# The last part's two layer normalisations on GpSimd in place of VectorE, in a re-drawn order of steps

## The chip, the cores and the metric

The kernel runs on one core of a Trainium2 chip. Each engine of the core runs its own list of instructions, and they meet through semaphores: TensorE (PE; its weight loads are listed apart as PEld), VectorE (DVE), ScalarE (ACT), GpSimd (POOL), and SyncE (SP), which issues DMAs. The metric is the device time of one execution in microseconds, the median of several.

## The reference

The input is x, 16 batches of 128 tokens of 128 features, and a context of 77 rows for each batch, all float32. In outline:

```
x = x + autocorr(norm(x), ctx)                   # the search part
x = x + local_layers(norm(x))                    # two layers, 8 heads, window 64, gated feed-forward
x = x + cross(norm(x), ctx)                      # the last part, first half
x = x + bit_linear(silu(conv3(bit_linear(norm(x), w1))), w2)   # the last part, second half

norm(x) = (x - mean) / sqrt(var + 1e-5)          # over the 128 features
cross(z, c):
    c2s = softmax(Qc(z) Ks(c)^T) Vs(c)
    s2c = interpolate(softmax(Qs(c) Kc(z)^T) Vc(z))
    g = sigmoid([c2s, s2c] Wg + bg);  return g * c2s + (1 - g) * s2c
bit_linear(x, w): x is rounded to 8 bits by its row's largest magnitude, w to -1, 0, 1
```

So the last part has two of these normalisations: one ahead of `cross`, and one ahead of the quantised feed-forward.

## The kernel before, in words

The 16 batches run in four groups of four (NG, NB). For each group there are about 250 *steps* with short names: those of the search part (`sst sct sxn spk stx spq sco sdw hank vprime agg`), of the two attention layers (`norm yT pq pk pv ss rot tq tk scores sm nm pT o wo`), of the gated feed-forward (`hs xn hT gu down`), and of the last part (`z_moments zn zT qc ks vs qs kc vc s1 s2 p1 p2 p1T c2s a s2c g mix mixT quant dT hc h hq hqT ffn`). In the last part a group is worked on in chunks: groups 0 and 1 whole, groups 2 and 3 in two chunks of two batches (CHUNKS, L148).

What is done when is set by one table, the string ORDER (L155): 1,000 words such as `zn.3.0`, step, group and further indices. Every engine walks the whole table from the start and does its own share of each step, if it has one (a dictionary `work` at the end of each engine's block). So the table fixes the order on each engine; across engines only semaphores hold. The eight PSUM banks are handed out in the table's order too (`bank_uses`), and a step that needs a bank waits until its former use is over. SyncE's loads and stores hang on steps as well.

The steps that matter here, by engine:

- A layer normalisation takes four pieces of work. VectorE computes mean and variance and adds the epsilon (`moments`, L963 to L969). GpSimd raises that to the power -0.5 (`deviation`, L734). VectorE subtracts the mean and multiplies, one instruction for each batch (`normalise`, L976). TensorE then transposes the result. In the last part this happens twice: after the local layers (moments in the step `z_moments`, normalisation in the step `zn`, `cross_tokens`, transposes in `zT`) and after the attention over the context (moments at the end of `mixT`, L1164 and following; normalisation at the head of `quant`, in `quantised_tokens`, then the largest magnitude of a row, L1182).
- Both write the buffer `zn`; the means are in `fmeanvar`, the powers in `frstd`.
- The search part's first steps on TensorE: `sct` transforms the context of a group (L1417), ScalarE copies it (L1255), and `spk` projects it (L1435, L1440). `sxn` on VectorE normalises a group's tokens (L834), four instructions.
- The local attention: `pq`, `pk`, `pv` project queries, keys and values (L1486). ScalarE squares (L1277), VectorE sums the squares (`ss`, L1021), GpSimd makes inverse norms from them (L743, L744), VectorE multiplies with the rotary tables (`rot`, L1036, L1039, L1044), and GpSimd multiplies by the inverse norm (L755); the result, `qk`, is turned by TensorE (`tq`, `tk`, L1478). The softmax of the scores ends with a product on GpSimd (`nm`, L765).
- The last part: `s1` and `s2` are scores; VectorE takes their row maxima (`largest_scores`, L1127), ScalarE the exponentials (`exponentials`, L1341), VectorE divides by the sums (`p1`, `p2`, L1140 to L1142), TensorE turns (`p1T`) and applies (`a`), ScalarE copies (L1322). `mix` is VectorE's gated sum of the two outputs (L1152, L1154). `quant` rounds the rows, `hc` is the first quantised product with the convolution (VectorE's share L1199, L1201), `h` its transposes with ScalarE's SiLU (L1369), `hq` VectorE's rounding of the hidden rows (L1207 to L1214), `hqT` their transposes with a copy (L1363), `ffn` the last product and VectorE's sum (L1219).
- ScalarE works from one table of functions at a time; between exponentials and SiLU it loads another (ACT_TABLE_LOAD).
- `warm` steps (L1709, L1710) are products on zeros that occupy TensorE during the first loads.

A normalisation of the last part is written so before:

```
def last_deviations(name):
    return lambda g, c: deviation(g, (name, c), fvar_ready, fvareps, frstd, frstd_ready, *CHUNKS[g][c])
```

Of the kernel before, what the change touches and what calls it, by code (L numbers as in the profile page):

```python
# [139 lines left out]
def row_array(i):  # L140
# [22 lines left out]
    pT.0.0.0 agg.1 pT.0.0.1 nm.0.1.1 sct.2 tq.0.2 pv.0.2 ss.0.3.1 o.0.0 pT.0.1.0 norm.1.0 sst.2 tq.0.3 wo.0.0
    yT.1.0.0 scores.0.2 pT.0.1.1 rot.0.3.1 norm.1.1 pq.1.0 pk.1.0 o.0.1 sm.0.2.0 ss.1.0.0 pk.1.1 tk.0.3 w1g.0
    rot.1.0.0 nm.0.2.0 ss.1.0.1 wo.0.1 sm.0.2.1 vprime.2 tq.1.0 scores.0.3 rot.1.0.1 pv.0.3 sm.0.3.0 hs.0.0.0
    nm.0.2.1 pT.0.2.0 sm.0.3.1 magnitudes.0 xn.0.0.0 nm.0.3.0 pq.1.1 spk.2 rounding.0 hT.0.0.0 tk.1.0 pT.0.2.1
    gu.0.0.0.0 ss.1.1.0 gu.0.0.0.1 o.0.2 gu.0.0.0.2 nm.0.3.1 sxn.2 pT.0.3.0 scores.1.0 rot.1.1.0 down.0.0.0 ss.1.1.1
    pT.0.3.1 stx.2 rot.1.1.1 o.0.3 yT.0.1.0 sm.1.0.0 wo.0.2 wo.0.3 pq.0.4 sm.1.0.1 hs.0.0.1 ss.0.4.0 xn.0.0.1 spq.2
    pk.0.4 rot.0.4.0 hT.0.0.1 pq.0.5 ss.0.4.1 gu.0.0.1.0 gu.0.0.1.1 gu.0.0.1.2 nm.1.0.0 tq.1.1 sco.2 nm.1.0.1 pv.1.0
    down.0.0.1 tk.1.1 rot.0.4.1 ss.0.5.0 pk.0.5 pv.1.1 ss.0.5.1 pT.1.0.0 yT.0.1.1 yT.1.0.1 pT.1.0.1 scores.1.1 sdw.2  # L170
    sct.3 pq.1.2 taps.0 sm.1.1.0 tq.0.4 o.1.0 rot.0.5.0 sm.1.1.1 nm.1.1.0 pv.0.4 hank.2 tk.0.4 ss.1.2.0 sst.3 pk.1.2
    rot.0.5.1 pq.1.3 ss.1.2.1 nm.1.1.1 spk.3 scores.0.4 tq.0.5 sm.0.4.0 pk.1.3 stx.3 sxn.3 rot.1.2.0 tk.0.5 pv.0.5
    pT.1.1.0 pT.1.1.1 scores.0.5 sm.0.4.1 o.1.1 tq.1.2 nm.0.4.0 rot.1.2.1 ss.1.3.0 pT.0.4.0 sm.0.5.0 nm.0.4.1
    sm.0.5.1 ss.1.3.1 rot.1.3.0 pq.0.6 wo.1.0 wo.1.1 nm.0.5.0 pk.0.6 hs.1.0.0 pT.0.4.1 nm.0.5.1 tk.1.2 pv.1.2
    scores.1.2 rot.1.3.1 xn.1.0.0 tq.1.3 hT.1.0.0 sm.1.2.0 ss.0.6.0 pv.1.3 rot.0.6.0 nm.1.2.0 o.0.4 pq.0.7 ss.0.6.1
    gu.1.0.0.0 gu.1.0.0.1 ss.0.7.0 gu.1.0.0.2 pT.0.5.0 tk.1.3 sm.1.2.1 pT.0.5.1 wo.0.4 scores.1.3 rot.0.6.1 nm.1.2.1
    agg.2 tq.0.6 o.0.5 pv.0.6 sm.1.3.0 wo.0.5 pk.0.7 sm.1.3.1 pT.1.2.0 norm.2.0 hs.0.1.0 down.1.0.0 ss.0.7.1 pv.0.7
    rot.0.7.0 xn.0.1.0 yT.1.1.0 nm.1.3.0 spq.3 rot.0.7.1 yT.2.0.0 vprime.3 pT.1.2.1 tk.0.6 nm.1.3.1 ss.2.0.0 pq.2.0
    o.1.2 pq.2.1 rot.2.0.0 pT.1.3.0 ss.2.0.1 pk.2.0 rot.2.0.1 tk.0.7 pT.1.3.1 scores.0.6 tq.0.7 sm.0.6.0 ss.2.1.0
    sm.0.6.1 wo.1.2 hT.0.1.0 vs.0.0 nm.0.6.0 scores.0.7 o.1.3 rot.2.1.0 sm.0.7.0 sco.3 pq.1.4 pk.2.1 nm.0.6.1 wo.1.3  # L180
    tk.2.0 pv.2.0 ss.2.1.1 pT.0.6.0 ks.0.0 ss.1.4.0 tq.2.0 sm.0.7.1 hs.1.0.1 nm.0.7.0 rot.2.1.1 pk.1.4 pT.0.6.1
    xn.1.0.1 gu.0.1.0.0 gu.0.1.0.1 o.0.6 hT.1.0.1 ss.1.4.1 rot.1.4.0 gu.0.1.0.2 nm.0.7.1 scores.2.0 gu.1.0.1.0
    tq.2.1 rot.1.4.1 gu.1.0.1.1 gu.1.0.1.2 pT.0.7.0 ss.1.5.0 tq.1.4 pq.1.5 pT.0.7.1 tk.2.1 sm.2.0.0 down.0.1.0
    sm.2.0.1 down.1.0.1 nm.2.0.0 wo.0.6 o.0.7 scores.2.1 pv.2.1 pk.1.5 pT.2.0.0 pv.1.4 sdw.3 sm.2.1.0 nm.2.0.1
    rot.1.5.0 ss.1.5.1 yT.1.1.1 wo.0.7 pv.1.5 tk.1.4 norm.2.1 rot.1.5.1 yT.2.0.1 pT.2.0.1 qs.0.0 sm.2.1.1 hs.0.1.1
    scores.1.4 nm.2.1.0 pq.2.2 sm.1.4.0 nm.2.1.1 tq.1.5 o.2.0 pT.2.1.0 pq.2.3 ss.2.2.0 pk.2.2 rot.2.2.0 xn.0.1.1
    tk.1.5 pT.2.1.1 pv.2.2 sm.1.4.1 scores.1.5 o.2.1 ss.2.2.1 nm.1.4.0 rot.2.2.1 sm.1.5.0 wo.2.0 hT.0.1.1 pq.1.6
    sm.1.5.1 wo.2.1 nm.1.4.1 pv.2.3 nm.1.5.0 ss.2.3.0 hs.2.0.0 rot.2.3.0 gu.0.1.1.0 gu.0.1.1.1 pT.1.4.0 pq.1.7
    xn.2.0.0 gu.0.1.1.2 pk.2.3 ss.2.3.1 ss.1.6.0 tk.2.2 tq.2.2 hT.2.0.0 rot.2.3.1 down.0.1.1 pT.1.4.1 gu.2.0.0.0
    z_moments.0.0 gu.2.0.0.1 gu.2.0.0.2 tq.2.3 scores.2.2 sm.2.2.0 zn.0.0 nm.1.5.1 rot.1.6.0 o.1.4 pT.1.5.0 pk.1.6  # L190
    pv.1.6 pT.1.5.1 ss.1.6.1 rot.1.6.1 zT.0.0 pk.1.7 nm.2.2.0 tk.2.3 o.1.5 sm.2.2.1 wo.1.4 agg.3 qc.0.0 ss.1.7.0
    wo.1.5 nm.2.2.1 scores.2.3 hank.3 norm.3.0 pv.1.7 tq.1.6 sm.2.3.0 down.2.0.0 kc.0.0 yT.2.1.0 yT.3.0.0 sm.2.3.1
# [1571 lines left out]
```

How the kernel before makes its waits and increments, by code:

```python
    def wait(self, eng, g, n):  # L333
        eng.wait_ge(self.sem, self.at[(g, n)] * self.step)
# [8 lines left out]
    def link(self, eng, ins):  # L343
        self.n += 1
        ins.then_inc(self.sem, 1)
        eng.wait_ge(self.sem, self.n)
# [11 lines left out]
    def wait_for(self, pe, g, free=None, read=()):  # L358
        need = {}
        for name, more in [(name, 2) for name in read] + ([(free, 1)] if free is not None else []):
            k, n = BANK_AT[(g, name)]
            need[k] = max(need.get(k, 0), n + more)
        for k, n in need.items():
            pe.wait_ge(self.freed[k], n)
# [5 lines left out]
    def wait_read(self, eng, g, name):  # L371
        k, n = BANK_AT[(g, name)]
        eng.wait_ge(self.freed[k], n + 2)
# [1 line left out]
    def wait_filled(self, eng, g, name):  # L376
        k, n = BANK_AT[(g, name)]
        eng.wait_ge(self.filled[k], n + 1)
# [268 lines left out]
            def load_delays(g):  # L648
                if g:
                    banks.wait_read(sp, g - 1, "agg")
                else:
                    sp.wait_ge(pool_set, 1)
                sp.wait_ge(stored[g], 16)
                hank_loaded.raised_by(sp.dma_start(
                    hank[0:S, :, :], bass.AP(delays.tensor, g * (NB * 2 * T) + T - S, [[1, S], [2 * T, NB], [1, T]])))
# [54 lines left out]
        @block.gpsimd  # L711
# [6 lines left out]
            pool.memset(ones[:, :], 1.0)  # L718
            pool.memset(hank[:, :, :], 1.0)
            pool.memset(gel[:, 2, :], 1.0)
            pool.memset(yT[:, :, :], 0.0).then_inc(pool_set, 1)
            pool.wait_ge(pool_set, 1)
            rsteps = Chain(sem("rotary_pool_steps"))
```

## Time and profile before

| | |
|---|---|
| median of three runs | 527.35 us (525.64 to 527.47) |
| the profiled execution | 529.08 us, of which the span of the trace is 527.3 us |
| TensorE, busy | 488.3 us (93%) |
| VectorE, busy | 448.2 us (85%) |
| ScalarE, busy | 381.6 us (72%) |
| GpSimd, busy | 300.0 us (57%) |
| mean granted clock of TensorE | 0.953 |
| instructions in the trace | 10,762 |

The busy time of an engine counts its work, not its register and semaphore instructions; shares are of the span. The granted clock is the share of full speed that TensorE was given, from 0.5 to 1. The span is some 2 us shorter than the execution, since starting and ending lie outside the trace. The rows that matter are in a section of their own below, in groups; a row of a timeline has its start, its length, the engine, the line, the operation, the tensors written and read with their shapes, how many instructions it stands for, and in brackets the idle time before it with what ended it.

### The profile page before, as it was taken

The numbers are of one execution on the slowest core, as the hardware profiler recorded it, in microseconds if no ns is written. First come the engines' busy times: TensorE is split into PE (matmuls) and PEld (weight loads), VectorE is DVE, ScalarE is ACT, GpSimd is POOL, SyncE is SP. The second block draws the span as 40 slices with busy tenths as digits, with TensorE's granted clock in tenths as the row PEclk, the third lists the DMA queues.
The fourth block names the chain that finished last, engine by engine and source line by source line (L and its number), as shares of the span: only waits on it lengthen the run. The fifth ranks groups of instructions, "written<-read, shape, count | busy, mean of one in ns | idle before, by whom it ended". The sixth has DMA issues, their size and how long they took to land.

```text
span 527.3 us, 10762 instructions
## 1 busy us (share of the span) xinstructions
PE 488.3 (93%) x3518; PEld 361.1 (68%) x3520; DVE 448.2 (85%) x1253; ACT 381.6 (72%) x1073; POOL 300.0 (57%) x320
## 2 busy tenths in 40 slices
...
DMA packets 10882, 11.29 MB, mean 21 GB/s; under 512 B 535, under 2 KB 9931, under 8 KB 10700
## 3 DMA queue, kind: packets, MB, share of 16 engines
...
q10 hardware_dynamic: 751, 0.81, 0.6%
...
## 4 chain that ended last, share of the span: by engine, by line
PE 60%; DVE 21%; ACT 8%; POOL 5%; issue 4%; DMA 1%; DVEq 0%; POOLq 0%; ACTq 0%
PE bank L1486 19%; PE bank L1478 11%; PE bank L1495 8%; PE bank L1552 5%; PE bank L1570 5%; PE bank L1603 4%; POOL rnorm L744 2%; DVE hconv L1201 2%; POOL qk L755 2%; PE bank L1547 2%; DVE hconv L1199 2%; PE bank L1440 1%; ACT prob L1292 1%; PE bank L1590 1%; PE bank L1435 1%
## 5 line engine op out<-in xcount | busy, mean ns | idle before, releaser
L744 POOL TENSOR_TENSOR rnorm<-ssqc,minus_half 128x8 f32<-128x8 f32 x64 | 108.1, 1689 | 5.3
L1486 PE MATMUL bank<-late_weights,yT 128*128 128x512 f32 x192 | 99.5, 614 | 0.2
L1292 ACT ACTIVATE prob<-bank,nmax 128x128 f32<-128x128 f32 x256 | 90.7, 383 | 7.4 <-DVE nmax L1050 7.1
L755 POOL TENSOR_TENSOR qk<-t_cos,rnorm 128x512 f32<-128x512 f32 x64 | 66.6, 1042 | 42.5 <-issue 37.7
L765 POOL TENSOR_TENSOR prob<-prob,rinv 128x512 f32<-128x512 f32 x64 | 67.1, 1052 | 21.0 <-DVE rinv L1058 21.0
L1292 ACT ACTIVATION_READ_ACCUMULATOR prob<-bank,nmax 128x1 f32 x256 | 57.0, 223 | 0.0
L1277 ACT ACTIVATE sq<-bank 128x512 f32<-128x512 f32 x64 | 38.5, 616 | 12.7 <-PE bank L1486 11.6
L1044 DVE TENSOR_TENSOR t_cos<-t_cos,t_sin 128x512 f32<-128x512 f32 x64 | 45.8, 715 | 2.2
L1603 PE MATMUL bank<-zT,w1g 128*128 128x256 f32 (+1 forms) x192 | 46.6, 381 | 0.1
L1050 DVE TENSOR_REDUCE nmax<-bank 128x4 f32<-128x512 f32 x64 | 43.1, 678 | 3.9 <-PE bank L1552 3.8
L1021 DVE TENSOR_REDUCE ssq<-sq 128x8 f32<-128x512 f32 x64 | 42.8, 674 | 2.3 <-ACT sq L1277 2.1
L1255 ACT ACTIVATE probT<-bank 128x512 f32<-128x512 f32 x64 | 38.6, 620 | 7.2 <-PE bank L1478 7.1
L1039 DVE TENSOR_TENSOR t_sin<-bank,rope 128x512 f32<-128x512 f32 x64 | 43.5, 679 | 0.0
L1036 DVE TENSOR_TENSOR t_cos<-bank,rope 128x512 f32<-128x512 f32 x64 | 43.4, 678 | 0.0
L1478 PE MATMUL bank<-cst,qk 128*128 128x128 f32 x256 | 39.3, 278 | 3.6 <-POOL qk L755 3.2
L1478 PEld LDWEIGHTS bank<-cst,qk 128*128 128x128 f32 x256 | 30.7, 143 | 17.1 <-issue 8.5
L1486 PEld LDWEIGHTS bank<-late_weights,yT 128*128 128x128 f32 x192 | 31.1, 193 | 13.5 <-issue 11.7
L1478 PE MATMUL bank<-cst,prob 128*128 128x128 f32 x256 | 38.0, 276 | 0.8 <-POOL prob L765 0.8
L1603 PEld LDWEIGHTS bank<-zT,w1g 128*128 128x128 f32 (+1 forms) x192 | 32.5, 178 | 8.4 <-issue 2.2
L1478 PEld LDWEIGHTS bank<-cst,prob 128*128 128x128 f32 x256 | 30.3, 142 | 11.2 <-issue 7.7
L1552 PE MATMUL bank<-kT,qT 64*128 64x128 f32 x512 | 37.2, 285 | 0.0
L1552 PEld LDWEIGHTS bank<-kT,qT 64*128 64x128 f32 x512 | 31.1, 187 | 7.3 <-issue 7.3
...
## 6 DMA issues: line engine op xcount, KB each, us to landing
...
```

Source lines behind the costliest of these rows:

```text
L744: rnorm_ready.raised_by(pool.tensor_tensor(rnorm[:, p, heads], ssqc[:, p, heads], minus_half[:, 0:HEADS], ALU.pow))
L755: qk_ready.raised_by(pool.tensor_tensor(qk[:, p, part, :].rearrange("p (h d) -> p h d", h=HEADS), t_cos[:, p, part, :].rearrange("p (h d) ...
L765: prob_ready.raised_by(pool.tensor_tensor(prob[:, p, s, :, :], prob[:, p, s, :, :], rinv[:, p, HALF * s:HALF * s + HALF].unsqueeze(2).to_b ...
L1036: dve.tensor_tensor(t_cos[:, p, part, :].rearrange("p (h d) -> p h d", d=DH), u[:, :].rearrange("p (h d) -> p h d", d=DH), cos, ALU.mult)
L1039: ins = dve.tensor_tensor(t_sin[:, p, part, :].rearrange("p (h c d) -> p h c d", c=2, d=DH // 2), u[:, :].rearrange("p (h c d) -> p h c d" ...
L1044: sum_ready.raised_by(dve.tensor_tensor(t_cos[:, p, part, :], t_cos[:, p, part, :], t_sin[:, p, part, :], ALU.add))
L1050: nmax_ready.raised_by(dve.tensor_reduce(nmax[:, ATTN_AT[(g, i)] % 2, HALF * s:HALF * s + HALF], banks.of(g, ("sim", i, s))[:, :].rearrang ...
L1292: ins = act.activation(prob[:, p, s, h, :], banks.of(g, ("sim", i, s))[:, h * 128:h * 128 + 128], ACT.Exp, bias=nmax[:, p, HALF * s + h:HA ...
L1478: ins = pe.transpose(u[0:rows, n * width:(n + 1) * width], part, (ident if idn is None else idn)[0:width, 0:width])
L1486: ins = pe.matmul(bk.of(g, name)[0:rows, 0:cols], lhsT, rhs, start=(n == 0), stop=(n == len(pairs) - 1))
L1552: ins = pe.matmul(banks.of(g, name)[:, h * 128:h * 128 + 128], qT[64 * s:64 * s + 64, p, h, :], kT[64 * s:64 * s + 64, p, h, :], start=Fal ...
L1603: ins = pe.matmul(banks.of(g, name)[0:HT[j], 256 * n:256 * n + 256], w1g[:, l, at:at + HT[j]], tokens, start=True, stop=True)
```

## The change

The step `zn` goes out of the table. GpSimd, once it has raised a chunk's variances to the power -0.5, waits for its own result and normalises the chunk itself, one instruction for each batch, for both normalisations of the last part and all groups; the last of a chunk's instructions raises `z_ready`. VectorE's `cross_tokens` is dropped, and `quantised_tokens` waits for `z_ready` where it normalised. TensorE's `zT` waits for the same signal under the name of `z_moments`. Counted on the engines: 32 instructions leave VectorE and 32 come to GpSimd.

```
-         "fin": "z_moments zn zT qc ks vs qs kc vc s1 s2 p1 p2 p1T c2s a s2c g mix mixT quant dT hc h hq hqT ffn"}
+         "fin": "z_moments zT qc ks vs qs kc vc s1 s2 p1 p2 p1T c2s a s2c g mix mixT quant dT hc h hq hqT ffn"}
...
-    warm.0.23 norm.0.1 yT.0.0.0 warm.0.24 vprime.1 sst.1 ss.0.0.0 pq.0.0 yT.0.0.1 rot.0.0.0 pq.0.1 sxn.1 pk.0.0
+    warm.0.23 norm.0.1 yT.0.0.0 warm.0.24 sct.1 sst.1 spk.1 ss.0.0.0 sxn.1 pq.0.0 rot.0.0.0 pk.0.0 ss.0.0.1 ss.0.1.0
...
-            def last_deviations(name):
-                return lambda g, c: deviation(g, (name, c), fvar_ready, fvareps, frstd, frstd_ready, *CHUNKS[g][c])
+            def last_normalised(name, src):
+
+                def normalise(g, c):
+                    deviation(g, (name, c), fvar_ready, fvareps, frstd, frstd_ready, *CHUNKS[g][c])
+                    frstd_ready.wait(pool, g, (name, c))
+                    for b in batches_of(g, c):
+                        last = pool.tensor_scalar(zn[:, b, :], src[:, b, :], fmeanvar[:, b, 0:1], frstd[:, b:b + 1],
+                                                  ALU.subtract, ALU.mult)
+                    z_ready.raised_by(last)
+                return normalise
...
-                "z_moments": last_deviations("z_moments"), "s2c": difference, "mixT": last_deviations("mixT")}
+                "z_moments": last_normalised("z_moments", x2), "s2c": difference, "mixT": last_normalised("mixT", x3)}
...
-            def cross_tokens(g, c):
-                z_ready.raised_by(normalise(g, ("z_moments", c), lambda b: x2[:, b, :], zn, fmeanvar, frstd, frstd_ready,
-                                            batches_of(g, c)))
...
-                fsteps.link(dve, normalise(g, ("mixT", c), lambda b: x3[:, b, :], zn, fmeanvar, frstd, frstd_ready,
-                                           batches_of(g, c)))
-
+                z_ready.wait(dve, g, ("mixT", c))
...
-                z_ready.wait(pe, g, ("zn", c))
+                z_ready.wait(pe, g, ("z_moments", c))
```

The table itself is drawn anew from the 44th word on, with 994 words in place of 1,000. SyncE's order is the same in both. ScalarE loads its table of functions 32 times in place of 31. Three places show how steps have moved; line numbers behind the table are a few higher in the changed kernel (L1417 is L1419, L1486 is L1488, L976 is L984, L1341 is L1343).

**TensorE at the opening, the first group's first projections.** Before (`cst,y` are the transposes of the normalised tokens, `wvo,ctxT` the context values `vprime` of the next group, `late_weights,yT` the projections `pq`, `pk`, `pv`):

```order
L1709 MATMUL bank<-silb 128x512
L1710 MATMUL bank<-silb 128x512
L1495 MATMUL bank<-wvo,ctxT 77x128 x4
L1486 MATMUL bank<-late_weights,yT 128x512
L1478 MATMUL bank<-cst,y 128x128 x2
L1486 MATMUL bank<-late_weights,yT 128x512 x2
L1417 MATMUL bank<-cst,cross 128x128 x4
L1435 MATMUL bank<-corr_rows 128x512
L1440 MATMUL bank<-early_weights,gated 128x128 x4
L1486 MATMUL bank<-late_weights,yT 128x512
L1478 MATMUL bank<-cst,qk 128x128 x4
```

After:

```order
L1711 MATMUL bank<-silb 128x512
L1712 MATMUL bank<-silb 128x512
L1419 MATMUL bank<-cst,cross 128x128 x4
L1437 MATMUL bank<-corr_rows 128x512
L1442 MATMUL bank<-early_weights,gated 128x128 x4
L1488 MATMUL bank<-late_weights,yT 128x512 x2
L1480 MATMUL bank<-cst,y 128x128 x2
L1488 MATMUL bank<-late_weights,yT 128x512 x2
L1428 MATMUL bank<-cst,attn 128x128 x4
L1488 MATMUL bank<-late_weights,yT 128x512
L1437 MATMUL bank<-corr_rows 128x512
L1442 MATMUL bank<-early_weights,gated 128x128 x4
```

The next group's context transform and its projection (`cst,cross`, `early_weights,gated`) stand ahead of the first projection, the context values are gone from this place, and the next group's token transform (`cst,attn`) with its projection comes before the first turn of a rotated half (`cst,qk`, the last row before).

**VectorE at the first quantisation of group 2** (`xn` is the feed-forward normalisation, `fvareps` the last step of the moments, `gel` the gated hidden product, the rows from L1182 or L1184 on the rounding). Before:

```order
L969 TENSOR_SCALAR hvareps<-hmeanvar 128x2
L976 TENSOR_SCALAR xn<-bank,hmeanvar,hrstd 128x128 x2
L1164 TENSOR_TENSOR x<-bank,x 128x256
L963 BN_STATS fstats<-x 128x6 x2
L965 MEMSET pause 128x1
L967 BN_AGGR fmeanvar<-fstats 128x2 x2
L969 TENSOR_SCALAR fvareps<-fmeanvar 128x2
L1092 SCALAR_TENSOR_TENSOR gel<-bank,early_weights,gel 128x256 x2
L976 TENSOR_SCALAR zn<-x,fmeanvar,frstd 128x128 x2
L1182 TENSOR_REDUCE amax<-zn 128x2
```

After:

```order
L977 TENSOR_SCALAR hvareps<-hmeanvar 128x2
L1156 SCALAR_TENSOR_TENSOR gated<-gated 128x2x128
L1158 SCALAR_TENSOR_TENSOR gated<-gated 128x2x128
L984 TENSOR_SCALAR xn<-bank,hmeanvar,hrstd 128x128 x2
L1100 SCALAR_TENSOR_TENSOR gel<-bank,early_weights,gel 128x256 x2
L1168 TENSOR_TENSOR x<-bank,x 128x256
L971 BN_STATS fstats<-x 128x6 x2
L973 MEMSET pause 128x1
L975 BN_AGGR fmeanvar<-fstats 128x2 x2
L977 TENSOR_SCALAR fvareps<-fmeanvar 128x2
L1100 SCALAR_TENSOR_TENSOR gel<-bank,early_weights,gel 85x256
L1184 TENSOR_REDUCE amax<-zn 128x2
```

The pair of normalisations is gone; two gated sums (`gated<-gated`) stand between the feed-forward variance and its normalisation, and one gated product instead of two between the last variance and the maximum.

**ScalarE around the last exponentials** (group 3; `gated<-bank` at L1369 or L1371 is the SiLU of hidden rows, `attn<-bank,nm` the exponentials, the copies of L1322 or L1324 what TensorE waits for next). Before:

```order
L1369 ACTIVATE gated<-bank 128x512
L1341 ACT_TABLE_LOAD
L1341 ACTIVATE attn<-bank,nm 128x77 x4
L1341 ACTIVATE attn<-bank,nm 77x128 x4
L1363 ACTIVATE silT<-bank 128x512
L1369 ACT_TABLE_LOAD
L1369 ACTIVATE gated<-bank 128x512
L1322 ACTIVATE cross<-bank 128x256
L1322 ACTIVATE attn<-bank 77x256
```

After:

```order
L1365 ACTIVATE silT<-bank 128x512
L1371 ACTIVATE gated<-bank 128x512
L1343 ACT_TABLE_LOAD
L1343 ACTIVATE attn<-bank,nm 128x77 x2
L1343 ACTIVATE attn<-bank,nm 77x128 x2
L1343 ACTIVATE attn<-bank,nm 128x77 x2
L1365 ACTIVATE silT<-bank 128x512
L1324 ACTIVATE cross<-bank 128x256
L1324 ACTIVATE attn<-bank 77x256
L1343 ACTIVATE attn<-bank,nm 77x128 x2
```

The last SiLU of group 2 stands ahead of the exponentials, no table is loaded between the exponentials and the copies, and the last two exponentials come behind the copies.

## Rows read from the trace of the kernel before

**Rows 1.** Page, part 1: busy time of each engine, share of the span, instructions.

```profile
PE 488.3 (93%) x3518; PEld 361.1 (68%) x3520; DVE 448.2 (85%) x1253; ACT 381.6 (72%) x1073; POOL 300.0 (57%) x320
```

**Rows 2.** Windows: stretch, its length, busy time by engine, granted clock, DMA.

```profile
100.00:450.00 350.00, 344.18 (x2649) 257.19 (x2648) 309.58 (x813) 296.52 (x864) 240.55 (x249) 1.00 0.02 5
456.30:480.80 24.50, 18.93 (x117) 15.27 (x116) 23.16 (x80) 15.45 (x34) 2.65 (x4) 1.00 0.00 1
485.00:494.00 9.00, 7.51 (x34) 6.25 (x32) 5.75 (x19) 3.79 (x10) 0.72 (x1) 0.50 0.06 17
51.00:54.00 3.00, 3.00 (x8) 1.11 (x8) 2.57 (x10) 2.04 (x10) 2.75 (x3) 0.52 0.00 0
```

**Rows 3.** Timeline at 51 us (start, length, instruction, [idle before]); page, part 5.

```profile
50.93 1.00 PE L1478 MATMUL bank<-cst,qk 128*128 128x128 f32 x4 [2.29 <-POOL qk L755]
...
L1478 PE MATMUL bank<-cst,qk 128*128 128x128 f32 x256 | 39.3, 278 | 3.6 <-POOL qk L755 3.2
```

**Rows 4.** Groups by line, then three lines' own view (min/median/max ns, first, last).

```profile
L976 DVE TENSOR_SCALAR zn<-x,fmeanvar,frstd 128x128 f32<-128x128 f32 x32 | 9.2, 339 | 0.9 <-POOL frstd L734 0.8
...
L743 POOL TENSOR_SCALAR ssqc<-ssq x64: 234/241/725, 35.9 to 420.1; 128x8 f32<-128x8 f32 x64
L774 POOL TENSOR_TENSOR xs<-x,y x8: 724/727/735, 97.0 to 398.8; 128x256 f32<-128x256 f32 x8
L755 POOL TENSOR_TENSOR qk<-t_cos,rnorm x64: 1035/1042/1045, 37.9 to 425.7; 128x512 f32<-128x512 f32 x64
```

**Rows 5.** VectorE's timeline towards the end.

```profile
454.00 0.73 DVE L976 TENSOR_SCALAR xn<-bank,hmeanvar,hrstd 128x128 f32<-128x128 f32 x2 [0.81 <-POOL hrstd L734]
...
456.36 0.88 DVE L1092 SCALAR_TENSOR_TENSOR gel<-bank,early_weights,gel 128x256 f32<-128x256 f32 x2 [0.28 <-ACT gel L1311]
457.15 0.60 DVE L976 TENSOR_SCALAR zn<-x,fmeanvar,frstd 128x128 f32<-128x128 f32 x2
...
459.56 0.42 DVE L1152 SCALAR_TENSOR_TENSOR gated<-gated 128x256 f32<-128x256 f32 x1
...
480.77 1.20 DVE L1127 TENSOR_REDUCE nm<-bank 128x2 f32<-128x154 f32 x4
...
482.67 0.68 DVE L1207 TENSOR_REDUCE amax<-gated 128x1 f32<-128x512 f32 x1
...
484.87 0.42 DVE L1140 TENSOR_REDUCE amax<-attn 77x2 f32<-77x256 f32 x1
```

**Rows 6.** GpSimd's timeline, the power of group 3's first chunk.

```profile
496.52 0.70 POOL L734 TENSOR_TENSOR frstd<-fvareps,minus_half 128x2 f32<-128x2 f32 x1 [5.06 <-DVE fvareps L969]
```

**Rows 7.** ScalarE's timeline behind the last exponentials.

```profile
483.78 1.28 ACT L1369 ACT_TABLE_LOAD   x1
485.08 0.60 ACT L1369 ACTIVATE gated<-bank 128x512 f32<-128x512 f32 x1
...
507.66 0.60 ACT L1369 ACTIVATE gated<-bank 128x512 f32<-128x512 f32 x1 [4.07 <-PE bank L1478]
```

**Rows 8.** TensorE's timeline in the same place.

```profile
482.81 0.44 PE L1478 MATMUL bank<-cst,attn 128*77 128x128 f32 x2 [0.60 <-DVE attn L1142]
...
486.26 1.22 PE L1495 MATMUL bank<-attn 77*128 77x128 f32 x4 [0.88 <-ACT attn L1322]
```

**Rows 9.** Timelines of the opening: TensorE, VectorE, GpSimd.

```profile
31.64 1.04 PE L1495 MATMUL bank<-wvo,ctxT 128*77 128x128 f32 x8
32.52 1.02 PE L1486 MATMUL bank<-late_weights,yT 128*128 128x512 f32 x2
...
37.35 1.16 PE L1440 MATMUL bank<-early_weights,gated 128*128 128x128 f32 x8
...
35.30 0.68 DVE L1036 TENSOR_TENSOR t_cos<-bank,rope 128x512 f32<-128x512 f32 x1
...
37.23 1.84 DVE L834 TENSOR_SCALAR attn<-attn,search_moments,search_rstd 128x128 f32<-128x128 f32 x4
...
37.95 1.04 POOL L755 TENSOR_TENSOR qk<-t_cos,rnorm 128x512 f32<-128x512 f32 x1
```

More of the change, by code:

```diff
@@ L163 @@
[L163 to L192, printed above, removed]
```

122 lines of the change are left out of this document (76 added, 46 removed).

## Prediction

> **What bounds the kernel now.** I read the page first, then the busy time by stretch, then what each engine waited for, then the two ends of the span instruction by instruction. On the page TensorE is busy 488.3 us, 93% of the span [rows 1]: a reader should take from it that the whole rest is some 39 us, and ask where it lies. The stretches answer [rows 2]. From 100 to 450 us TensorE is busy 344.18 of 350 us, so whatever is moved there is worth 5.8 us at the very most; VectorE has 309.58 us of work in it, GpSimd 240.55. TensorE has idle time only at the two ends. At the opening it waits 2.29 us for the fourth rotated half (qk) of GpSimd, most of the 3.2 us that it waits for rotated halves in the whole span [rows 3], and right behind that wait the granted clock of 51 to 54 us is 0.52, the lower level of 1.2 GHz for nearly all of it [rows 2]. At the end, from 456.3 to 480.8 us, VectorE is busy 23.16 of 24.5 us and TensorE 18.93 [rows 2]: there VectorE is the bound. Behind it the last group's attention over the context is a chain through all engines, at the lower clock again (0.50 from 485 to 494 us).
>
> The profiled execution took 529.08 us, with a span of 527.3; the three plain runs have a median of 527.35. I work out differences on the trace and take them off 527.35; off 529.08 they would give 1.73 more.
>
> **The change, part by part.**
>
> *The normalisations.* 32 VectorE instructions go, 9.2 us in all, 339 ns the mean [rows 4], and 32 on GpSimd come. The trace has no GpSimd instruction of this shape. Nearest from below is its one-input instruction of 8 elements a partition, 241 ns; from above its two-input sum of 256 elements, 727 ns, and the two-input product of 512 elements, 1,042 ns [rows 4]. From 256 to 512 elements it rises by 315 ns, 1.23 ns an element; 241 + 120 x 1.23 = 389 ns, an estimate. I take 0.39 us (bounds 0.24 and 0.73), nearer to the lower row, because the added instruction has one tensor input and 128 elements: a pair is 0.8 us, the four of an unsplit group 1.6 us, all 32 are 12.5 us. The Trainium skill's page GPSIMD Engine Reference, section 4.1 Engine selection, says that GpSimd is about twice as slow as VectorE with two inputs and near line rate with one. At twice VectorE's 339 ns an instruction would take 0.68 us, an estimate from that page, and the sum below would be some 1.2 us smaller, since VectorE waits for two of the pairs; at VectorE's own 0.34 it would be 0.2 us larger. No row here times the one-input case at this size.
>
> *Groups 0 and 1 and the first chunk of group 2.* These 18 instructions (7.0 us on GpSimd, 6.1 us off VectorE) lie between 100 and 450 us. TensorE is full there, so VectorE's relief is hidden: nothing. What it costs if GpSimd's own time is not covered is the second rival.
>
> *VectorE's last stretch.* Four pairs leave it, 0.60 us each (the first at 457.15) [rows 5]. The second pair of group 2 and both of group 3 have other VectorE work between variance and use in the changed order for longer than GpSimd needs (0.70 for the power [rows 6], 0.8 for the pair, 0.1 between): they simply go, 3 x 0.55 = 1.6 us. The first pair of group 2 does not: today 0.28 of waiting, two gated products (0.88) and the pair (0.60) lie between variance and maximum [rows 5]; now 0.70 + 0.8 + 0.2 = 1.7 us of GpSimd do, the same length, but one product of 0.44 has been moved elsewhere: 0.4 us lost. Against that, the feed-forward normalisation at 454.00 has 0.81 us of waiting for GpSimd's power in front of it, and the changed order puts two gated sums (0.42 each, as at 459.56) into that wait: 0.8 us won [rows 5]. Together -2.0.
>
> *ScalarE's table and the quantised hidden rows.* Now ScalarE loads a table (1.28 us) and does a SiLU (0.60, until 485.68) between the last exponentials and the two copies that let TensorE go on at 486.26, 0.6 later, after 0.88 us of waiting [rows 7, 8]. The changed order has that SiLU ahead of the exponentials; the load behind them is then needed only at 507.66, where ScalarE sat idle for 4.07 us [rows 7]. In exchange VectorE quantises one more set of hidden rows (482.67 to 484.87, 2.20 us) before the first maximum of these scores, now at 480.77 [rows 5]. So that maximum comes at 480.77 - 2.0 + 2.2 = 481.0. From it to the end of the transposes it is 2.48 us now (482.81 + 0.44 [rows 8]) with four maxima in it (1.20 [rows 5]), of which the changed order needs two first: 1.9 to 2.5, I take 2.0. With the copies TensorE goes on at 481.0 + 2.0 + 0.6 = 483.6 in place of 486.26: -2.7 us, with VectorE's -2.0 already in it.
>
> *The last two chunks.* For the first of them GpSimd's power ends at 497.22 [rows 6], and VectorE's pair follows at once; now GpSimd's pair follows, 0.1 + 0.8 for 0.6: +0.3. For the second, eight convolution steps stand between variance and use both before and after, longer than 0.70 + 0.9: the pair goes, -0.6. The last output product is cut in two around the last transpose; I leave that out. End of the program: -2.7 + 0.3 - 0.6 = -3.0 us.
>
> *The opening.* In the changed order TensorE does the transform and projection of the next group's context before the first query projection, and VectorE normalises that group's tokens before the first rotation. From the durations of now [rows 9]: transform and projection are eight passes each (1.16) from 31.64, with a ScalarE pass between them (0.60, as the SiLU of rows 7), to 34.6; query 1.0, its squares 0.6, their sums 0.68 give 36.9; the token normalisation 1.84 gives 38.7; the rotation (35.30 to 37.23) 1.93 gives 40.6; GpSimd's product 1.04 gives 41.7, against 39.0 now. The first half is 2.7 us later. But TensorE has more to do meanwhile: two value projections, a key projection (each as long as a query) and another transform stand ahead of the turn that is waited for now, over 4 us, so the 2.29 us wait is filled. New waits are 0 to 2.4: 0.60 for ScalarE's pass, and up to 1.84, since VectorE comes to the spectrum product that TensorE now meets early only after that normalisation. I take 1.7, because nothing hides the first and something the second: -2.29 + 1.7 = -0.6. With the wait I expect the lower clock of 51 to 54 us to go, which cost 3.0 x 0.48 = 1.4 us. Opening: -2.0 us; bounds +2.7, if the late first half passes to TensorE whole, and -3.7, if no new wait shows.
>
> *Middle.* The table is re-drawn everywhere; what TensorE can gain is 5.8 us, what it can lose no row bounds. I take 0.
>
> Sum: -3.0 - 2.0 = -5.0; 527.35 - 5.0 = **522.4 us** (524.1 for an execution like the profiled one).
>
> **Rivals.**
>
> *The opening gives nothing back (22%).* The 2.7 us of the late first half pass to TensorE, and only the end is won: -0.3, 527.0 us, or 525 with half of it. For it: VectorE is busy 2.57 of 3 us behind the wait [rows 2]. Against: the work listed above.
>
> 4 of these 22% are another mechanism: while GpSimd runs the end's 12 added instructions, VectorE's two-input ones stand still, 12 x 0.39 = 4.7 us back, 527.1 us. The trace speaks against it: GpSimd's 64 products of 512 elements lie between 1,035 and 1,045 ns [rows 4], beside a VectorE that is busy 88% of the time [rows 2]. The Trainium skill's page GPSIMD Engine Reference, section 1 Specifications, says that GpSimd shares its SBUF interface with VectorE and contends with instructions of two SBUF inputs; by that rule those products would scatter, and they don't.
>
> *GpSimd's queue (22%, slower).* The 18 instructions in the middle stand in the queue in front of rotated halves and normalised probabilities, for which TensorE waits. At the upper bound they are 18 x 0.73 = 13.1 us, in blocks of up to 2.9 us behind a power of over 0.70. TensorE waits only 3.2 us for rotated halves now [rows 3], so there is cover; but 2.9 us is nearly three products. Once more than 7.6 of the 13.1 us show on TensorE, the change is slower by over 0.5% net; if 12 show, 534.4; at 10, 527.35 - 5.0 + 10 = 532.4, which I take.
>
> *The clock stays up (14%).* If the shorter waits of the end also keep the clock at its upper level from 485 to 494 us, half of the 7.51 us of TensorE work there [rows 2] goes, 3.8: 518.6 us. Against: its waits there are mostly on other engines, which do not get faster.
>
> **How the numbers follow.** Forecast 42%, its own range 520 to 525. What a measurement of this kernel can tell from no change is about 0.5%, 2.6 us. Faster: 42 + 14 = 56%. Same: 22%. Slower: 22%. For 8 in 10 the range goes from 516.5 (the clock case with an opening that meets no new wait) to 531, which leaves out the upper half of the queue case and little at the low end.
>
> **What would show it.** Right: TensorE's wait at 51 us gone and a granted clock near 1.0 behind it; the added GpSimd instructions near 0.4 us; TensorE going on behind the last exponentials sooner, by about 2.7 us counted from the end of the middle; VectorE waiting about 1 us for GpSimd before the first maximum of groups 2 and 3. Wrong: GpSimd instructions above 0.7 us with TensorE's waits for qk well above 3.2 us; TensorE busy under 340 of 350 us in the middle; the first rotated half later than 42 us with an idle TensorE behind it.

## The result and the profile after

The changed kernel takes **533.39 us** (median of 4 runs, 531.28 to 535.0) against 526.5 us for the kernel before (4 runs, the three shown earlier among them): a ratio of 1.0119, 95% interval 1.0087 to 1.015. It is slower by 1.2%; forecast were 522.4 us and a range of 516.5 to 531. The profiled execution took 534.33 us with a span of 532.5; the sections below compare it with the one of before (529.08 and 527.3).

A lower clock is not the reason: the mean granted clock of its four runs is 0.954 to 0.972, that of the kernel before, over all its executions beside the experiments, 0.949 to 0.969. Along with its clock the time of the unchanged kernel itself goes from 525.2 us (0.966) to 531.6 us (0.949), so a difference of 2 us between two single executions says little.

The windows of the changed kernel over the same stretches, with two more at the end (stretch, length, busy time by engine with the instructions counted, granted clock, DMA):

```profile
100.00:450.00 350.00, 339.62 (x2607) 252.47 (x2606) 308.48 (x773) 293.54 (x853) 258.91 (x266) 1.00 0.02 6
...
51.00:54.00 3.00, 2.92 (x35) 2.60 (x35) 2.86 (x8) 1.41 (x3) 1.91 (x2) 1.00 0.03 7
485.00:494.00 9.00, 6.91 (x62) 5.92 (x60) 8.15 (x28) 7.91 (x20) 0.00 (x0) 1.00 0.01 2
```

Against [rows 2]: from 100 to 450 us TensorE is busy 339.62 us where it was busy 344.18, at the same full clock. That is 4.6 us of work that was not done there, in the stretch for which the prediction had put nothing. The clock is at its upper level at 51 us, as forecast, and also from 485 to 494 us, where it was at 0.50 before.

The added instructions, by their line (first the spread min/median/max in ns, then who waited for them, us and times):

```profile
L794 POOL TENSOR_SCALAR zn<-x,fmeanvar,frstd x32: 791/799/1132, 236.4 to 508.9; 128x128 f32<-128x128 f32 x32
...
  DVE amax L1184: 10.6, 5
  ACT znT L1324: 1.0, 2
  PEld bank L1480: 1.0, 1
  PE bank L1480: 0.8, 1
```

A GpSimd normalisation takes 0.80 us, not 0.39, and lies above the upper bound of 0.73 too. All 32 are 26.2 us in place of the 9.2 that VectorE needed [rows 4]. What waited for them is above all VectorE, 10.6 us in five places; TensorE waited for them once, 0.8 us. VectorE's five places are these, from its timeline:

```profile
282.61 0.69 DVE L1184 TENSOR_REDUCE amax<-zn 128x4 f32<-128x512 f32 x1 [3.42 <-POOL zn L794]
...
384.93 0.69 DVE L1184 TENSOR_REDUCE amax<-zn 128x4 f32<-128x512 f32 x1 [2.58 <-POOL zn L794]
...
464.14 0.42 DVE L1184 TENSOR_REDUCE amax<-zn 128x2 f32<-128x256 f32 x1 [2.12 <-POOL zn L794]
...
471.74 0.42 DVE L1184 TENSOR_REDUCE amax<-zn 128x2 f32<-128x256 f32 x1 [0.77 <-POOL zn L794]
...
502.30 0.42 DVE L1184 TENSOR_REDUCE amax<-zn 128x2 f32<-128x256 f32 x1 [1.73 <-POOL zn L794]
```

All are the second normalisation, in front of the quantisation; the first two, 6.0 us, lie in the stretch where TensorE is full. How such a wait reaches TensorE is seen around the first one, on all engines:

```profile
278.31 1.01 POOL L734 TENSOR_TENSOR frstd<-fvareps,minus_half 128x4 f32<-128x4 f32 x1 [1.16 <-DVE fvareps L977]
...
279.42 3.15 POOL L794 TENSOR_SCALAR zn<-x,fmeanvar,frstd 128x128 f32<-128x128 f32 x4
282.54 0.72 POOL L734 TENSOR_TENSOR hrstd<-hvareps,minus_half 128x2 f32<-128x2 f32 x1
...
283.23 1.04 POOL L765 TENSOR_TENSOR prob<-prob,rinv 128x512 f32<-128x512 f32 x1
284.33 0.66 PE L1480 MATMUL bank<-cst,prob 128*128 128x128 f32 x4 [1.62 <-POOL prob L765]
...
287.11 1.10 PE L1488 MATMUL bank<-late_weights,yT 128*128 128x512 f32 x2 [1.24 <-DVE xn L984]
```

GpSimd is busy with power and four normalisations from 278.31 to 282.57. Behind them in its queue stand a feed-forward power, asked for at 279.1, and a softmax product whose inverse sums were there at 279.2. VectorE stands still for 3.42 us with the feed-forward normalisation queued behind its wait. So TensorE waits twice, 1.62 us for the product and 1.24 us for VectorE.

All that TensorE waits for from 100 to 450 us is 9.8 us (before: 5.5). The lines on GpSimd and VectorE (in all, times, longest):

```profile
PE bank L1480 <- POOL prob L765: 3.0, 3, 1.6
PE bank L1480 <- DVE gated L1192: 2.0, 1, 2.0
PE bank L1480 <- POOL qk L755: 1.4, 2, 1.1
PE bank L1488 <- DVE xn L984: 1.2, 1, 1.2
...
PE bank L1480 <- POOL zn L794: 0.8, 1, 0.8
```

So 5.2 us are waits for GpSimd, most of them for softmax products and rotated halves, and 3.2 us are waits for VectorE, right behind its own two waits (`gated` at 387.90 us is the quantised rows behind the second).

### The profile page after: what moved, and what is told of

It is laid out like the page before. It is cut to its first block, busy times and chain, and to the rows that moved or that the text cites. A ratio compares the mean times of both kernels' runs of the same rounds, so it can differ in the third digit from the quotient of the medians.

```text
span 532.5 us, 10768 instructions
## 1 busy us (share of the span) xinstructions
PE 484.2 (91%) x3518; PEld 356.8 (67%) x3520; DVE 448.6 (84%) x1221; ACT 384.3 (72%) x1074; POOL 330.3 (62%) x352
## 4 chain that ended last, share of the span: by engine, by line
PE 54%; DVE 26%; POOL 9%; issue 5%; ACT 3%; DMA 1%; DVEq 0%; POOLq 0%; ACTq 0%
PE bank L1488 18%; PE bank L1480 9%; PE bank L1497 7%; PE bank L1605 6%; PE bank L1554 4%; PE bank L1572 4%; POOL zn L794 3%; POOL rnorm L744 2%; DVE t_cos L1044 2%; DVE t_sin L1047 2%; DVE ssq L1029 2%; DVE hconv L1203 2%; DVE hconv L1201 1%; PE bank L1549 1%; DVE t_cos L1052 1%
## 5 line engine op out<-in xcount | busy, mean ns | idle before, releaser
L744 POOL TENSOR_TENSOR rnorm<-ssqc,minus_half 128x8 f32<-128x8 f32 x64 | 109.5, 1711 | 5.3
L1488 PE MATMUL bank<-late_weights,yT 128*128 128x512 f32 x192 | 98.1, 609 | 2.2 <-DVE xn L984 1.2
L1052 DVE TENSOR_TENSOR t_cos<-t_cos,t_sin 128x512 f32<-128x512 f32 x64 | 53.1, 830 | 2.2
L1605 PE MATMUL bank<-zT,w1g 128*128 128x256 f32 (+1 forms) x192 | 48.1, 388 | 0.0
L1488 PEld LDWEIGHTS bank<-late_weights,yT 128*128 128x128 f32 x192 | 31.1, 191 | 15.7 <-issue 12.3
L1480 PE MATMUL bank<-cst,qk 128*128 128x128 f32 x256 | 38.2, 274 | 1.5 <-POOL qk L755 1.4
L743 POOL TENSOR_SCALAR ssqc<-ssq 128x8 f32<-128x8 f32 x64 | 18.7, 292 | 29.8 <-DVE ssq L1029 29.8
```

What stands on the lines that cost most here:

```text
L744: rnorm_ready.raised_by(pool.tensor_tensor(rnorm[:, p, heads], ssqc[:, p, heads], minus_half[:, 0:HEADS], ALU.pow))
L1052: sum_ready.raised_by(dve.tensor_tensor(t_cos[:, p, part, :], t_cos[:, p, part, :], t_sin[:, p, part, :], ALU.add))
L1480: ins = pe.transpose(u[0:rows, n * width:(n + 1) * width], part, (ident if idn is None else idn)[0:width, 0:width])
L1488: ins = pe.matmul(bk.of(g, name)[0:rows, 0:cols], lhsT, rhs, start=(n == 0), stop=(n == len(pairs) - 1))
L1605: ins = pe.matmul(banks.of(g, name)[0:HT[j], 256 * n:256 * n + 256], w1g[:, l, at:at + HT[j]], tokens, start=True, stop=True)
```

## The experiments

Two theories were tried. **A**: the GpSimd instructions are the cost, by their length and by those who wait for them. **B**: the re-drawn order is the cost. For B spoke that VectorE's sum of two SBUF tensors (`rot`) has grown (groups by line before, and page of the changed kernel, part 5; busy us in all, mean ns):

```profile
L1044 DVE TENSOR_TENSOR t_cos<-t_cos,t_sin 128x512 f32<-128x512 f32 x64 | 45.8, 715 | 2.2
...
L1052 DVE TENSOR_TENSOR t_cos<-t_cos,t_sin 128x512 f32<-128x512 f32 x64 | 53.1, 830 | 2.2
```

**1. Old order, GpSimd normalises.** The changed code with the old table less its six `zn` words.

```
-ORDER = (994 words as re-drawn)
+ORDER = (the 1,000 words of before, without zn.0.0 zn.1.0 zn.2.0 zn.2.1 zn.3.0 zn.3.1)
```

> The order of the kernel before, with the six zn words dropped and both normalisations on GpSimd as in the change. Theory A (the added GpSimd instructions are the cost: 800 ns each in the changed kernel instead of 0.39 us, with 10.6 us of VectorE waiting for them): about as slow as the changed kernel, 531 to 535 us, with VectorE's wait for zn at 8 us or more. Theory B (the re-drawn order is the cost: in it VectorE's sum of two SBUF tensors meets GpSimd's products in 17 places instead of 5 and is stretched to 1.0 to 1.5 us): 526 to 529 us, with the sum's mean near 715 ns.

Measured: 537.07 us, ratio 1.0195 (1.016 to 1.023). The sum's mean is 740 ns. B's range is far off, and the cost is there without the new order: 10.4 us above the kernel before. But the time lies above A's range too, and the waits are not those of A:

```profile
PE bank L1479 <- POOL zn L793: 3.0, 2, 2.5
...
DVE amax L1183 <- POOL zn L793: 2.8, 3, 1.3
```

VectorE waits 2.8 us for the normalisations, not 8 or more; TensorE waits 3.0 us for them itself. So the GpSimd instructions cost time in either order, but whom they hold up depends on the order.

**2. New order, VectorE normalises.** The code of before with the re-drawn table and `zn` right in front of each `zT`.

```
+    ... zn.0.0 zT.0.0 ... zn.1.0 zT.1.0 ... zn.2.0 zT.2.0 ... zn.3.1 zT.3.1 ...
```

> The re-drawn order with a zn word put back in front of every zT, and both normalisations on VectorE as before. Theory A: as fast as the kernel before or faster, 522 to 527 us, since the order's own gains at the end stay. Theory B: 530 to 534 us, with the mean of VectorE's two-tensor sum near 830 ns as in the changed kernel.

Measured: 541.22 us, ratio 1.0273 (1.0228 to 1.0318), the slowest of all and above the ranges of both theories. By itself that would speak for B, but the trace names another cause, one of this experiment's own (TensorE's waits):

```profile
PE bank L1477 <- DVE zn L975: 11.2, 5, 3.4
```

TensorE waits 11.2 us for these normalisations: right in front of `zT` they come too late on VectorE's list. The sum's mean is 750 ns here, so B's sign is missing too. The experiment was repeated with another place for `zn` (5).

**3. Forms of the GpSimd instruction**, in four of the twelve places.

```
-    pool.tensor_scalar(zn[:, b, :], src[:, b, :], fmeanvar[:, b, 0:1], frstd[:, b:b + 1], ALU.subtract, ALU.mult)
+    # by place, in short: (src, 0.01, 1.01, subtract, mult) | (src, frstd, None, mult) | (src, 1.01, None, mult) | all four batches, 0.01, 1.01
```

> The changed kernel, with other forms of GpSimd's normalisation in four places: two constants in place of the two values a row (group 0, second normalisation), one value a row and one operation (group 1, first), four batches in one instruction with two constants (group 1, second), one constant (group 2, first). These leave mean or deviation out. If the per-row values make the instruction dear, those with constants take about 0.39 us for 128 elements and 0.9 us for 512; if it is the two operations, those with one operation are near half of 0.80 us; if it is a price per element, all 128-element forms stay at 0.8 us and the 512-element one is at 2.5 us or more.

Measured: 528.52 us (one run). GpSimd's groups by form (busy us in all, mean ns):

```profile
L801 POOL TENSOR_SCALAR zn<-x,fmeanvar,frstd 128x128 f32<-128x128 f32 x16 | 12.9, 814 | 0.7
L804 POOL TENSOR_SCALAR zn<-x,frstd 128x128 f32<-128x128 f32 x4 | 2.7, 692 | 0.1
L806 POOL TENSOR_SCALAR zn<-x 128x128 f32<-128x128 f32 x4 | 2.5, 646 | 0.1
L808 POOL TENSOR_SCALAR zn<-x 128x128 f32<-128x128 f32 x4 | 2.1, 538 | 0.2
L798 POOL TENSOR_SCALAR zn<-x 128x512 f32<-128x512 f32 x1 | 1.9, 1933 | 0.1
```

With two constants, 128 elements take 646 ns and 512 take 1,933: (1,933 - 646) / 384 = 3.35 ns an element. None of the three cases came as expected: the price is a mixture. Most of it goes by the element, at nearly three times the 1.23 ns of the two-tensor rows [rows 4]; some 217 of the 646 ns are left over. The second operation adds 108 ns (646 - 538), and values by the row in place of constants some 150. GpSimd spends 22.1 us on normalising here, 4.1 less than in the changed kernel, and the one run is 4.9 us shorter than the changed kernel's median.

**4. The second normalisation back on VectorE.**

```
...
+                "z_moments": last_normalised("z_moments", x2), "s2c": difference, "mixT": last_deviations("mixT")}
...
-    z_ready.wait(dve, g, ("mixT", c))
+    fsteps.link(dve, normalise(g, ("mixT", c), lambda b: x3[:, b, :], zn, fmeanvar, frstd, frstd_ready, batches_of(g, c)))
```

> The changed kernel, with the second normalisation (in front of the quantisation) back on VectorE, in the same place of its order, and only the first on GpSimd. Theory A (GpSimd's dear instructions and the waits for them are the cost): VectorE's 10.6 us of waiting for zn goes, 5.4 us of its own normalising come back, and GpSimd has 13 us less: 526 to 530 us. Theory B (the re-drawn order is the cost): 531 to 535 us.

Measured: 528.54 us, ratio 1.003 (0.9997 to 1.0063), 4.9 us below the changed kernel. The sum's mean is still 829 ns, as long as in the changed kernel: the stretched sums that spoke for B remain, and the time goes back by 4.9 us, of the 7.8 that experiment 5 gives for the change.

**5. The order alone**, as 2, with `zn` half way between `z_moments` and `zT`.

```
...
+    z_moments.0.0 scores.2.2 o.1.4 ss.1.6.1 tq.2.3 ss.1.7.0 zn.0.0 sm.2.2.0 nm.1.5.1 pk.1.7 rot.1.6.0 down.2.0.0 zT.0.0
...
```

> The re-drawn order with both normalisations on VectorE, like the second experiment, but with each zn word half way between z_moments and zT, not right in front of zT. Theory A: TensorE's 11.2 us of waiting for zn mostly goes, and the time falls to 524 to 530 us. Theory B: the order itself is slow, 532 to 541 us.

Measured: 525.58 us, ratio 0.9978 (0.9951 to 1.0005). B falls: the re-drawn order is no slower than the old one, 1 us faster if anything. With experiment 2 it shows that a place 5 to 16 words later costs 15.6 us. The change on top of this order, GpSimd for VectorE, costs 533.39 - 525.58 = 7.8 us (7.4 by the ratios). TensorE's window from 100 to 450 us is full again, and of its waits there, 4.2 us in all, none is for GpSimd (window; then the lines on VectorE):

```profile
100.00:450.00 350.00, 345.27 (x2682) 259.68 (x2681) 314.02 (x819) 298.85 (x868) 240.07 (x249) 1.00 0.02 6
...
PE bank L1477 <- DVE t_sin L1038: 1.0, 1, 1.0
...
PE bank L1485 <- DVE xn L975: 0.7, 1, 0.7
...
PE bank L1477 <- DVE gated L1189: 0.5, 1, 0.5
```

**6. Two products of two tensors** in place of the instructions with values by the row; the same places, the same engine, one instruction a pass for a whole chunk.

```
-    for b in batches_of(g, c):
-        last = pool.tensor_scalar(zn[:, b, :], src[:, b, :], fmeanvar[:, b, 0:1], frstd[:, b:b + 1], ALU.subtract, ALU.mult)
+    rsteps.link(pool, pool.tensor_tensor(zn[:, a:b, :], src[:, a:b, :], fmeanvar[:, a:b, 0:1].to_broadcast([128, b - a, 128]), ALU.subtract))
+    frstd_ready.wait(pool, g, (name, c))
+    z_ready.raised_by(pool.tensor_tensor(zn[:, a:b, :], zn[:, a:b, :], frstd[:, a:b].unsqueeze(2).to_broadcast([128, b - a, 128]), ALU.mult))
```

> The changed kernel, with GpSimd's normalisation of a chunk as two products of two tensors over the whole chunk (a difference with the mean spread over the row, a product with the deviation). By the rows of its products, 4 batches take 2 x 1.04 us in place of 3.24, two batches 2 x 0.73 in place of 1.6: 26.2 us become 20. Theory A, by the third experiment's measure (5 us of time for 4 us of GpSimd): 527 to 530 us. If GpSimd's two-tensor instructions stretch VectorE's as the sums show, this is given back: 532 us or more.

Measured: 526.19 us, ratio 0.9997 (0.9976 to 1.0017), **7.2 us below the changed kernel**, by the form and the number of GpSimd's instructions (the difference also need not wait for the power). GpSimd's groups:

```profile
L796 POOL TENSOR_TENSOR zn<-zn,frstd 128x256 f32<-128x256 f32 x8 | 5.0, 619 | 0.6
L793 POOL TENSOR_TENSOR zn<-x,fmeanvar 128x256 f32<-128x256 f32 x8 | 4.9, 612 | 0.0
L793 POOL TENSOR_TENSOR zn<-x,fmeanvar 128x512 f32<-128x512 f32 x4 | 4.2, 1042 | 0.0
L796 POOL TENSOR_TENSOR zn<-zn,frstd 128x512 f32<-128x512 f32 x4 | 4.2, 1039 | 0.3
```

That is 18.3 us instead of 26.2: two passes of the cheap form are shorter than one of the dear form. TensorE's window from 100 to 450 us holds 343.87 us of work. VectorE still waits 7.2 us for the normalisations, in five places; what fell most is what TensorE waits for GpSimd in that window, from 5.2 to 0.8 us, while its waits for VectorE fell from 3.2 to 2.6. So in this stretch GpSimd's shorter queue gave back more than VectorE's shorter waits did.

**7. Only the covered pairs on GpSimd**: four pairs for which VectorE had no wait in the changed kernel.

```
+ON_POOL = {(2, ("z_moments", 1)), (3, ("z_moments", 0)), (3, ("z_moments", 1)), (3, ("mixT", 1))}
```

> The re-drawn order with VectorE normalising (as in the fifth experiment), but the four pairs that VectorE did not wait for in the changed kernel on GpSimd: the first normalisation of group 2's second chunk and of both chunks of group 3, and the second normalisation of the last chunk. Theory A with the prediction's own step (covered pairs simply go from VectorE's stretch, 0.55 us each): 525.6 - 2.2 = 523.4 us, and faster than the kernel before. If GpSimd's instructions cost also where VectorE has other work (a shared port, a late TensorE): 526 us or more.

Measured: 525.12 us, ratio **0.9948 (0.9924 to 0.9971)**: faster than both kernels, the lowest ratio of the study. Against experiment 5 it is 0.5 us by the medians and 1.6 by the ratios, not 2.2, and the two intervals overlap, so the gain of the four pairs by themselves isn't shown.

**8. The new opening alone.**

```
+ORDER = first 95 words as re-drawn, then those of before that are left
```

> The first 95 words of the re-drawn order, up to the second group's first normalisation, then the order of the kernel before for the rest; both normalisations on VectorE. The prediction's step on the opening: 2.0 us below the kernel before, 524.7 us (bounds -3.7 and +2.7). The rival, that the opening gives nothing back: 526.5 to 527 us.

Measured: 534.04 us, ratio 1.0107 (1.0073 to 1.014). Neither case came. The longest new wait is at the seam (TensorE's timeline):

```profile
73.14 1.56 PE L1569 MATMUL bank<-probT,vx 128*64 128x128 f32 x16 [3.65 <-issue]
```

TensorE waits 3.65 us at 73 us, presumably because the old rest does not fit what the new start leaves; that this is the whole loss isn't shown. The experiment says nothing of the opening inside its own order.

**9 and 10. The new end alone**, from step `p1.2.0` (449 us) on, with the change's GpSimd normalisations (9) and with VectorE's (10).

```
+ORDER = words of before up to p1.2.0, then those as re-drawn that are left
+ON_POOL = {second normalisation of groups 2 and 3, first of (2, 1), (3, 0), (3, 1)}   # 9; empty in 10
```

> The order of the kernel before up to its step p1.2.0 (at about 449 us), then the rest as the re-drawn order has it, with the change's GpSimd normalisation for the first of group 2's second chunk and of group 3 and for the second of groups 2 and 3; VectorE does the others. The prediction's step on the end: 3.0 us below the kernel before, 523.7 us, had GpSimd's instruction taken 0.39 us; at its 0.80 two places wait 0.8 us longer each, so 525.3 us. If the end gains nothing by the change: 526.5 to 528 us.

> As the ninth experiment, with VectorE doing all normalisations. By the prediction's step on ScalarE's table and the hidden rows, without VectorE's relief: the order alone gives 0.7 us at the last exponentials, and 526 us. If the reordered end is worth nothing without GpSimd: 526.5 to 528 us.

Measured: 527.85 us, ratio 1.0006 (0.9987 to 1.0025), and 528.02 us, ratio 1.0007 (0.9988 to 1.0027). The end gains nothing that could be measured, by its order or by GpSimd. In 9 VectorE waits 4.6 us for GpSimd in three places (2.1 the longest), about what its seven pairs at 0.60 us save.

**11 and 12. By place**: GpSimd for groups 0 and 1 only, and for groups 2 and 3 only, in the order of experiment 5.

```
+ON_POOL = {all of groups 0 and 1}   # 11
+ON_POOL = {all of groups 2 and 3}   # 12
```

> The re-drawn order; GpSimd normalises groups 0 and 1 (16 instructions, four at a time, between 236 and 385 us), VectorE groups 2 and 3. If the loss lies where TensorE is full (GpSimd's blocks of 3.2 us in front of rotated halves, softmax products and VectorE's quantisation): nearly all of the 7.8 us that the changed kernel is above the fifth experiment, 531 to 533 us. If it lies in the end's waits: 526 to 528 us.

> The reverse: GpSimd normalises groups 2 and 3 (16 instructions in pairs, the end), VectorE groups 0 and 1. If the loss lies in the middle: 525 to 527 us, since the end's three waits of VectorE (2.1, 0.8 and 1.7 us) are paid by four pairs that go. If it lies in the end's waits: 529 us or more.

Measured: 532.21 us, ratio 1.005 (1.0013 to 1.0088), and 527.78 us, ratio 1.0002 (0.9968 to 1.0036). The two share their runs of the kernel before, so they compare: the same number of instructions is dearer in the middle, by 2.5 us by the ratios and 4.4 by the medians, though the two intervals overlap and 12 lies above the range for a loss in the middle alone. TensorE's waits from 100 to 450 us say the same: 7.6 us in 11 and 6.4 in 12, beside 4.2 in experiment 5 and 9.8 in the changed kernel. Their windows (first 11, then 12):

```profile
100.00:450.00 350.00, 341.74 (x2635) 254.71 (x2634) 310.06 (x787) 295.03 (x857) 257.94 (x266) 1.00 0.02 6
```

```profile
100.00:450.00 350.00, 343.34 (x2648) 257.21 (x2647) 312.04 (x805) 298.45 (x863) 244.95 (x252) 1.00 0.02 6
```

Over five kernels with the re-drawn order, TensorE's work from 100 to 450 us falls, on the whole, as GpSimd's rises: 345.27 us beside 240.07 (5), 343.34 beside 244.95 (12), 343.87 beside 252.76 (6), 341.74 beside 257.94 (11), 339.62 beside 258.91 (the changed kernel). Experiment 2 is outside this row, 338.17 beside 240.82, since there TensorE waits for VectorE's normalisations. What the full engine is made to wait there it has to do later.

## Why the prediction was wrong

**The step that failed first is the price**: "1.23 ns an element; 241 + 120 x 1.23 = 389 ns ... nearer to the lower row, because the added instruction has one tensor input and 128 elements". It measured 799 ns. The slope was taken from two-tensor rows in the belief that an instruction with one tensor could only be cheaper; experiment 3 shows the opposite, 3.35 ns an element. The upper bound, 727 ns of a two-tensor sum of 256 elements, was therefore no bound. The Trainium skill's page GPSIMD Engine Reference, section 4.1 Engine selection, has one-input work near line rate and two-input work twice as slow; here even the lightest one-input form took 538 ns for 128 elements where VectorE's normalisation with two operations took 339, so the trace disagrees on the first, and the 0.68 us that the prediction worked out from the second was nearer, though still too low.

**"Middle. I take 0"** is the term that decided: -4.6 us of TensorE work from 100 to 450 us against the kernel before, -5.7 against experiment 5. The queue rival, slower at 532.4 us with 22%, was nearest to the case that came. It named the larger part of the way, rotated halves and softmax products late for TensorE: in this stretch the first rose from 0.3 to 1.4 us and the second from 0.8 to 3.0 (2.29 of the 3.2 us that TensorE waited for rotated halves before lay in the opening). The other part is VectorE's wait in front of the quantisation, with everything queued behind it, 3.2 us for TensorE. The prediction saw that wait only at the end. The rival had too few instructions as well: not 18 but 20 lie in this stretch, since the second chunk of group 2 is normalised for `zT` there too, in the kernel before in this row:

```profile
436.62 0.60 DVE L976 TENSOR_SCALAR zn<-x,fmeanvar,frstd 128x128 f32<-128x128 f32 x2 [0.81 <-POOL frstd L734]
```

They are 16.0 us at 0.80, above its upper bound of 13.1; of these the 7.6 that it asked for did not show on TensorE, but 4.6. That its 532.4 us came so near to 533.39 is in part luck: it added 10 to a gain of 5.0, where experiment 5 shows the order to gain 1 and the GpSimd instructions to cost 7.8. Some 2 us of the 7.8 lie outside this stretch, and no run assigns them.

**VectorE's last stretch, -2.0 us.** The covered pairs did go, but the first pair of group 2 made VectorE wait 2.12 us (1.7 less a product of 0.44 was worked out), and the second, counted as covered, 0.77. The feed-forward normalisation's wait fell from 0.81 to 0.15 us as forecast.

**ScalarE's table, -0.7 us on top.** The move took place as worked out. Timelines of the changed kernel:

```profile
487.98 1.28 ACT L1343 ACT_TABLE_LOAD   x1
...
489.27 1.47 ACT L1343 ACTIVATE attn<-bank,nm 128x77 f32<-128x77 f32 x6
...
491.94 0.66 PE L1497 MATMUL bank<-attn 77*128 77x128 f32 x4
...
509.54 1.28 ACT L1371 ACT_TABLE_LOAD   x1
```

No table is loaded between the exponentials and TensorE's next product (before: 0.88 us of waiting [rows 8]), and the load stands at 509.54. But counted from the last feed-forward transposes, at 456.07 before and 460.72 after, TensorE goes on 30.2 us later before (486.26) and 31.2 us later after (491.94). The 2.7 us are not there, and experiments 9 and 10 put the whole end at nothing.

**The last two chunks.** The first was to lose 0.3 us; VectorE waits 1.73 us at 502.30 behind a result of 0.61, where the pair took 0.60: 1.1 lost. The second pair did go, without a wait. Together that is half a microsecond lost, not 0.3 won.

**The opening.** The details came as forecast: the first product of GpSimd ends at 41.2 us (41.7 worked out; row below), the wait of 2.29 us is gone, and the clock at 51 us is at its upper level. The waits came otherwise: not 1.7 but 5.2 us of new ones between 30 and 110 us, for the 3.3 that went, so that TensorE's waits there rose from 5.4 to 7.3 us. Whether 2 us were gained isn't settled.

```profile
40.18 1.04 POOL L755 TENSOR_TENSOR qk<-t_cos,rnorm 128x512 f32<-128x512 f32 x1 [0.98 <-DVE t_cos L1052]
```

The same opening was run by experiments 11 and 12, and the granted clock from 0 to 100 us was 0.90 in the one (88.65 us busy) and 0.98 in the other (88.96 us): 79.8 and 87.2 us of work at the upper level. A single execution can't show 2 us there, and experiment 8 doesn't either.

**The clock rival** named a fact rightly: the clock did stay up from 485 to 494 us. The 3.8 us that it was to bring did not come: in experiments 9 and 10 the clock is at 1.00 there too, and they end at the time of the kernel before. Why isn't shown; in the changed kernel VectorE is busy 8.15 of the 9 us, and 1.5 of the 2.0 us that TensorE waits there are for it.

**The stalled VectorE**, put aside at 4%, was argued from the wrong side: "those products would scatter, and they don't". It looked at the wrong products: those of the rotated halves, which take the sum's result. The softmax products of the same size scattered in the kernel before already, up to 1,488 ns:

```profile
L765 POOL TENSOR_TENSOR prob<-prob,rinv x64: 1032/1040/1488, 59.3 to 438.9; 128x512 f32<-128x512 f32 x64
```

VectorE's sums scatter as well (last section). The Trainium skill's page GPSIMD Engine Reference, section 1 Specifications, on contention with instructions of two SBUF inputs, is borne out by the trace. As a cost it was second to the price: experiment 4 kept a mean of 829 ns and lost 3.0 us against experiment 5, for the stretched sums and 16 GpSimd instructions together.
